# Row sums taken one image earlier, the shift mixed with the statistics, and whole-image loads

**Profile.** How to read it: one execution, slowest core, us unless ns; L and a number is a source line. 1 busy time by engine, 2 the same in 40 slices (tenths; PEclk the granted TensorE clock), 3 DMA queues, 4 the chain that set the end, 5 groups by cost and what they waited for, 6 DMA issues and landing times. The chain is left out here.

```text
span 754.5 us, 8013 instructions
## 1 busy us (share of the span) xinstructions
PE 717.4 (95%) x1848; PEld 321.0 (43%) x1848; DVE 710.9 (94%) x780; ACT 654.7 (87%) x990; POOL 393.4 (52%) x549
## 2 busy tenths in 40 slices
PE   2699999999999999999999999999999999999996
PEld 0344444444444444444444444444444444444442
DVE  5889999999999999999999999999999999999995
ACT  5688998888998888998888998888998898998872
POOL 1935556445556445555445555445555446555461
PEclk9999999999999999999999999999999999999999
DMA  9999999999999999999999999999999999998547
GB/s 357 428 412 404 421 415 422 416 418 417 421 406 424 404 429 419 417 407 423 403 428 423 422 415 406 429 421 408 424 408 426 412 421 399 419 420 359 251 178 324
DMA packets 28990, 302.84 MB, mean 401 GB/s; under 512 B 3344, under 2 KB 3984, under 8 KB 4624
## 3 DMA queue, kind: packets, MB, share of 16 engines
q1 hardware_dynamic: 13968, 151.00, 49.1%
q10 hardware_dynamic: 14976, 151.33, 47.7%
HBM read 151.32 MB, written 150.99 MB: 401 GB/s over the span
## 5 line engine op out<-in xcount | busy, mean ns | idle before, releaser
L667 PE MATMUL ps<-s_ring,w_scaled 128*128 128x512 f32 x1152 | 554.7, 608 | 0.4 <-issue 0.4
L242 ACT ACTIVATE junk<-x_slots,shift 128x1536 bf16<-128x1536 f32 x192 | 301.2, 1569 | 7.9 <-DMA x_slots<-in_x 1.8
L667 PEld LDWEIGHTS ps<-s_ring,w_scaled 128*128 128x128 f32 x1152 | 205.1, 191 | 211.3 <-issue 209.2
L292 ACT ACTIVATE x_slots<-ps,bias 128x1024 f32<-128x1024 f32 x189 | 204.9, 1100 | 13.6 <-PE ps L667 5.6
L501 DVE TENSOR_TENSOR s_ring<-s_ring,x_slots 128x1425 f32<-128x1425 f32 (+2 forms) x96 | 214.1, 2231 | 0.0
L490 DVE SCALAR_TENSOR_TENSOR s_ring<-x_slots 128x2976 f32<-128x2976 f32 x64 | 211.2, 3300 | 2.6 <-DMA x_slots<-in_x 2.6
L670 PE MATMUL ps<-x_slots,w_plus_eye 128*128 128x512 f32 x372 | 189.9, 592 | 0.0
L427 POOL TENSOR_TENSOR s_ring<-s_ring,edge 128x64 f32<-128x64 f32 x32 | 104.9, 3277 | 134.4 <-DVE s_ring L501 134.4
L523 DVE SCALAR_TENSOR_TENSOR x_slots<-ps,bias,x_slots 128x1024 f32<-128x1024 f32 x99 | 126.2, 1276 | 4.7 <-PE ps L667 4.7
L510 DVE SCALAR_TENSOR_TENSOR s_ring<-x_slots 128x3072 f32<-128x3072 f32 x32 | 109.9, 3434 | 0.5 <-DMA x_slots<-in_x 0.5
L670 PEld LDWEIGHTS ps<-x_slots,w_plus_eye 128*128 128x128 f32 x372 | 70.7, 190 | 88.9 <-issue 88.9
(11 more groups left out here) (52 smaller groups left out, 348.0 us busy)
## 6 DMA issues: line engine op xcount, KB each, us to landing
x_slots<-in_x SPq DMA_DIRECT2D x95, 1536.0 KB, 11.4
out<-x_slots ACTq DMA_DIRECT2D x95, 1536.0 KB, 11.5
x_slots<-in_x SPq DMA_DIRECT2D x2, 768.0 KB, 5.9
out<-x_slots ACTq DMA_DIRECT2D x3, 512.0 KB, 4.3
fc<-in_fc ACTq DMA_DIRECT2D x2, 64.0 KB, 8.9
mean_mix<-in_mean_mix ACTq DMA_DIRECT2D x1, 64.0 KB, 5.2
gcn_w<-in_gcn_w ACTq DMA_DIRECT2D x1, 64.0 KB, 14.1
eye<-in_eye ACTq DMA_DIRECT2D x1, 64.0 KB, 20.1
```

Source lines behind the costliest of these rows:

```text
L242: nc.scalar.activation(junk[:, :], x_third(t, 0, h * HPIX, HPIX), ACT.Square, bias=of(shift, t), accum_out=stat(t, SQUARES + h)).then_inc( ...
L292: nc.scalar.activation(x_chunk(t, q), ps_chunk(q), ACT.Identity, bias=of(bias, t)).then_inc(act_took, 1)
L667: last = nc.tensor.matmul(bank, w_scaled[t % 2][:, :], s_third(t, j, pixel, BANK), start=how != SEEDED, stop=how != MIXED, skip_group_chec ...
```

**Old kernel.**

- median of 3 runs: 756.0 us (755.76 to 756.82)
- profiled execution, its own time: 756.27 us
- its span: 754.5 us
- TensorE matmul busy: 717.4 us (95%)
- VectorE busy: 710.9 us (94%)
- ScalarE busy: 654.7 us (87%)
- GpSimd busy: 393.4 us (52%)
- bytes moved, mean rate: 302.84 MB, 401 GB/s
- granted TensorE clock: 0.999

**Task.**

```python
def _gn(v, G=32, eps=1e-5):
    g = v.reshape(B_, G, C_ // G, H_, W_)
    m = jnp.mean(g, axis=(2, 3, 4), keepdims=True)
    s = jnp.var(g, axis=(2, 3, 4), keepdims=True)
    return ((g - m) / jnp.sqrt(s + eps)).reshape(v.shape)
...
    y = x.mean(axis=(2, 3))
    y = jax.nn.sigmoid(jax.nn.relu(y @ w_fc1.T) @ w_fc2.T)
    xg = x * y[:, :, None, None]
...
    # edges: each pixel from the one above, the one on its left, and itself
    norm = dinv[src] * dinv[dst]
    xw = xf @ gcn_w
    msg = xw[:, src, :] * norm[None, :, None]
    agg = jax.vmap(lambda m: jax.ops.segment_sum(m, dst, num_segments=n))(msg)
    out = agg + gcn_b
...
    x = x + _L0_conv_ref(_gn(x), L0_conv_w_fc1, L0_conv_w_fc2, L0_conv_gcn_w, L0_conv_gcn_b)
```

**Patch.** The images from 2 on are loaded in one transfer each, which waits for all three stores of the image that held the slot before. On VectorE the sums of rows move from image t+1 to image t+2, the other steps are put in another order, and the addition of 1 to the exponential goes to ScalarE. The first row of the next image becomes a further column of the statistics' matmul, and the shift mix of its own is dropped from image 2 on. On ScalarE the last take and the last store of an image move behind the weights of the next. The parameters are loaded from SyncE's queue.

```diff
         def wait_x(engine, t, j):
-            engine.wait_ge(x_in[t % SLOTS][j], 16 * (t // SLOTS + 1))
+
+            if in_thirds(t):
+                engine.wait_ge(x_in_third[t][j], 16)
+            else:
+                engine.wait_ge(x_in[t % SLOTS], 16 * (t // SLOTS + (0 if in_thirds(t % SLOTS) else 1)))
...
-            def load(t, j):
+            def load(t):
                 if t >= SLOTS:
-                    sp.wait_ge(out_stored[j], 16 * (t - SLOTS + 1))
-                sp.dma_start(x_third(t, j, 0, TPIX),
-                             x_dram[t, :, j * TPIX:(j + 1) * TPIX]).then_inc(x_in[t % SLOTS][j], 16)
+                    for j in range(THIRDS):
+                        sp.wait_ge(out_stored[j], 16 * (t - SLOTS + 1))
+                sp.dma_start(x_third(t, 0, 0, PIX), x_dram[t, :, :]).then_inc(x_in[t % SLOTS], 16)
...
+                act.wait_ge(expz_ready, t + 1)
+                nc.scalar.activation(of(expz1, t), of(expz, t), ACT.Identity, bias=1.0).then_inc(expz1_ready, 1)
...
             for t in range(IMAGES):
                 soon, later = t + 1 < IMAGES, t + 2 < IMAGES
+                if t:
+                    take(t - 1, 8)
+                take_bias(t)
                 if soon:
-                    take(t, 0)
-                    seed(t, 3)
                     square(t + 1, 2)
+                if t:
+                    store(t - 1, 2)
+                take(t, 0)
+                seed(t, 3)
+                if soon:
                     square(t + 1, 3)
...
                     store(t, 1)
                     scale_weights(t + 1)
-                    take(t, 8)
                     if later:
                         square(t + 2, 1)
-                    store(t, 2)
-                    take_bias(t + 1)
...
             for t in range(LAST):
-                add_up(t + 1, 0)
-                sum_rows(t + 1)
-                start_top(t + 1)
+                add_left(t, 1, 0, TROWS)
                 take(t, 1)
+                if t == 0:
+                    sum_rows(1)
                 add_up(t + 1, 1)
                 add_up_and_left(t + 1)
                 take(t, 4)
+                start_top(t + 1)
                 take_var(t + 1)
+                if t + 2 < IMAGES:
+                    sum_rows(t + 2)
                 take_dev(t + 1)
                 refine_rstd(t + 1)
                 end_top(t + 1)
                 take(t, 7)
                 scale_gate(t + 1)
-                add_left(t + 1, 1, 0, TROWS)
+                if t + 2 < IMAGES:
+                    add_up(t + 2, 0)
...
             def mix_stats(t):
...
-                pe.wait_ge(rows_summed, 2 * (t + 1))
+                pe.wait_ge(rows_summed, 2 * t + (2 if t in (0, LAST) else 3))
...
-                nc.tensor.matmul(ps_mean[:, 0:STATS], mean_mix[:, :], stat(t, 0, STATS), start=True,
+                columns = STATS if t in (0, LAST) else STATS + 1
+                nc.tensor.matmul(ps_mean[:, 0:columns], mean_mix[:, :], stat(t, 0, columns), start=True,
                                  stop=True).then_inc(stats_mixed, 1)
...
-                if t + 2 < IMAGES:
-                    after[5, 1] = lambda: mix_shift(t + 2)
```

More of the change, by code:

```diff
@@ L121, in gated_grid_gcn @@
         first_rows_in = sem("first_rows_in")
-        x_in = [[sem(f"x_in{n}_{j}") for j in range(THIRDS)] for n in range(SLOTS)]
+        x_in_third = [[sem(f"x_in_third{n}_{j}") for j in range(THIRDS)] for n in range(2)]
+        x_in = [sem(f"x_in{n}") for n in range(SLOTS)]
         out_stored = [sem(f"out_stored{j}") for j in range(THIRDS)]
@@ L144, in gated_grid_gcn @@
         expz_ready = sem("expz_ready")
+        expz1_ready = sem("expz1_ready")
         gate_steps = sem("gate_steps")
@@ L169, in x_rows, with in_thirds @@
             return x_third(t, 0, row * W, n * W).rearrange("p (r w) -> p r w", w=W)
+        def in_thirds(t):
+            return t < 2
         def wait_x(engine, t, j):
-            engine.wait_ge(x_in[t % SLOTS][j], 16 * (t // SLOTS + 1))
+            if in_thirds(t):
+                engine.wait_ge(x_in_third[t][j], 16)
+            else:
+                engine.wait_ge(x_in[t % SLOTS], 16 * (t // SLOTS + (0 if in_thirds(t % SLOTS) else 1)))
         def s_third(t, j, first, n):
@@ L212, in _, with load_third @@
         def _(sp):
-            def load(t, j):
+            def load_third(t, j):
+                sp.dma_start(x_third(t, j, 0, TPIX),
+                             x_dram[t, :, j * TPIX:(j + 1) * TPIX]).then_inc(x_in_third[t][j], 16)
+            def load(t):
                 if t >= SLOTS:
-                    sp.wait_ge(out_stored[j], 16 * (t - SLOTS + 1))
-                sp.dma_start(x_third(t, j, 0, TPIX),
-                             x_dram[t, :, j * TPIX:(j + 1) * TPIX]).then_inc(x_in[t % SLOTS][j], 16)
+                    for j in range(THIRDS):
+                        sp.wait_ge(out_stored[j], 16 * (t - SLOTS + 1))
+                sp.dma_start(x_third(t, 0, 0, PIX), x_dram[t, :, :]).then_inc(x_in[t % SLOTS], 16)
             FIRST = TPIX // 2
             sp.dma_start(x_third(0, 0, 0, FIRST), x_dram[0, :, 0:FIRST]).then_inc(first_rows_in, 16)
-            sp.dma_start(x_third(0, 0, FIRST, TPIX - FIRST), x_dram[0, :, FIRST:TPIX]).then_inc(x_in[0][0], 16)
-            for n in range(1, IMAGES * THIRDS):
-                load(n // THIRDS, n % THIRDS)
+            sp.dma_start(x_third(0, 0, FIRST, TPIX - FIRST), x_dram[0, :, FIRST:TPIX]).then_inc(x_in_third[0][0], 16)
+            load_third(0, 1)
+            load_third(0, 2)
+            for dst, src in ((fc1, fc1_dram), (fc2, fc2_dram), (gcn_w, gcn_w_dram), (gcn_b, gcn_b_dram), (eye, eye_dram)):
+                sp.dma_start(dst[:, :], src).then_inc(params_in, 16)
+            for j in range(THIRDS):
+                load_third(1, j)
+            for t in range(2, IMAGES):
+                load(t)
         @block.scalar
@@ L227, in take_shift @@
             def take_shift(t):
-                act.wait_ge(shift_mixed, t + 1)
-                nc.scalar.activation(of(shift, t), mixed(t, MIXED_SHIFT), ACT.Identity,
+                if t < 2:
+                    act.wait_ge(shift_mixed, t + 1)
+                else:
+                    act.wait_ge(stats_mixed, t)
+                    act.wait_ge(var_ready, t)
+                nc.scalar.activation(of(shift, t), mixed(t, MIXED_SHIFT) if t < 2 else ps_mean[:, STATS:STATS + 1], ACT.Identity,
                                      scale=2.0 * PIX / W).then_inc(shift_ready, 1)
@@ L267, in exp_gate @@
                 nc.scalar.activation(of(expz, t), mixed(t, MIXED_GATE), ACT.Exp, scale=-1.0).then_inc(expz_ready, 1)
+                act.wait_ge(expz_ready, t + 1)
+                nc.scalar.activation(of(expz1, t), of(expz, t), ACT.Identity, bias=1.0).then_inc(expz1_ready, 1)
             def scale_weights(t):
-                act.wait_ge(gate_steps, t * 3 + 3)
+                act.wait_ge(gate_steps, t * 2 + 2)
                 if t >= 2:
@@ L305, in _ @@
             act.dma_start(mean_mix[:, :], mean_mix_dram).then_inc(mean_mix_in, 16)
-            for dst, src in ((fc1, fc1_dram), (fc2, fc2_dram), (gcn_w, gcn_w_dram), (gcn_b, gcn_b_dram), (eye, eye_dram)):
-                act.dma_start(dst[:, :], src).then_inc(params_in, 16)
             nc.scalar.preload_act_table_set("natural_log_exp_and_others")
@@ L312, in _ @@
             take_moments(0)
+            guess_rstd(0)
             take_shift(1)
-            guess_rstd(0)
             seed(0, 0)
@@ L317, in _ @@
             exp_gate(0)
-            square(1, 0)
             act.wait_ge(params_in, N_PARAMS)
             scale_weights(0)
+            square(1, 0)
             square(1, 1)
-            take_bias(0)
             for t in range(IMAGES):
                 soon, later = t + 1 < IMAGES, t + 2 < IMAGES
+                if t:
+                    take(t - 1, 8)
+                take_bias(t)
                 if soon:
-                    take(t, 0)
-                    seed(t, 3)
                     square(t + 1, 2)
+                if t:
[3 more added lines that the diff above has]
+                if soon:
                     square(t + 1, 3)
@@ L337, in _ @@
                     take_moments(t + 1)
+                    guess_rstd(t + 1)
                     if later:
                         take_shift(t + 2)
-                    guess_rstd(t + 1)
                     take(t, 6)
@@ L348, in _ @@
                     scale_weights(t + 1)
-                    take(t, 8)
                     if later:
                         square(t + 2, 1)
-                    store(t, 2)
-                    take_bias(t + 1)
-                else:
-                    take(t, 0)
-                    seed(t, 3)
+                else:
                     store(t, 0)
@@ L555, in scale_gate @@
             def scale_gate(t):
-                dve.wait_ge(expz_ready, t + 1)
```

(32 more changed lines are left out.)

**After the run.** Slower: a run takes 38.7% more time than it did.

| | before | after |
|---|---|---|
| median | 756.0 us (5 runs, 755.52 to 756.82) | 1049.68 us (5 runs, 1047.09 to 1050.13) |
| ratio | | 1.3872 [1.3857, 1.3888] |
| span of the profiled execution | 754.5 us | 1044.9 us |
| TensorE busy | 717.4 us | 782.0 us |
| VectorE busy | 710.9 us | 703.5 us |

The account below looks back on a forecast made before the run. TensorE set the pace at 22.65 us an image; the change closes a ring of 4.9, 6, 11.4 plus 3, and 6.0, about 31.3 us. 28 times 8.7 is 244 us on 756.0: about 1000 us, range 920 to 1070.

Parts of the forecast that it names:

- the ring: Store, whole-image load, row sum, gate and weights wait on each other in turn; about 31.3 us an image against 22.65.
- the 28 turns: The closed ring forms in 28 images, each 8.7 us longer: 244 us on top of 756.0.
- From the weights to the last store: ScalarE after the scaled weights: a square, last take, bias and another square ahead of the store, about 4.9 us.
- The store of 1536 KB: Last store of an image, 1.5 MB, estimated at 6 us from the 4.3 that 512 KB took.
- The load of 4.7 MB: Whole-image load behind that store: 11.4 us at 413 GB/s plus some 3 us of fixed time and sharing.
- From the row sum to the next weights: Deviation, refinement, gate and weights after the load: 6.0 us, from the row at 318.47 to 324.52.
- about 12 us for the dropped shift mixes: On TensorE, dropping 29 shift mixes with their weight loads would be worth about 12 us at best.
- VectorE leaves little room: VectorE, busy 21.97 of an image's 22.65 us, leaves room for little more than that gain.
- the other side: Whole-image loads land before VectorE asks for their first row; saved shift mixes give about 744 us; faster 0.02.

**Why the prediction was right, and where its terms were off.**

**The main cause.** It was predicted that the row sum (VectorE's sum over an image's first row) and the whole-image load close a ring: VectorE asks, while image t is mixed, for a row of image t+3, whose load can't start before the last store of image t-1. The runs show it. VectorE waits 241.7 us for loads in the row sums, and the chain runs store, load, row sum, gate, weights, store, at 32.89 us an image instead of 22.67. In the turn that was read closely the store and the load alone take 22.5 us. With the load back in thirds, each behind the store of its own third, and all else of the change kept, the kernel took 755.73 us. With only the first row in a transfer of its own, the whole-image transfers kept, it took 777.66 us. With three transfers of a third behind the same wait for all stores, and a reader that waits for all three, it took 1079.62 us in one run. So it is neither the size of one transfer nor the new order, but what has to be done before the row sum can read its first row: all three stores, and then the landing of the whole image. Both runs that opened the ring took away both waits at once, so no run shows what each is worth alone; in the run with three transfers the first third landed 11 us before the last, so the wait for the whole image alone is worth, by estimate, about as much as the ring is too long there (34.06 less 22.67 is 11.4 us). Whole-image loads alone, in the kernel before, cost 45.5 us; the sums moved ahead, with loads in thirds, cost nothing (ratio 0.9995); both together cost 294 us.

**Slower, about 1000 us, range 920 to 1070.** Measured 1049.68 us: the direction, the mechanism and the 28 turns held; the ring was forecast at 31.3 us and took 32.9. Its terms, in the turn from one image's scaled weights to the next's, at 419.59 to 452.54 us in the trace of the kernel after:

- From the weights to the last store: forecast 4.9 us, measured 2.7 (419.59 to 422.31). The forecast put a whole second square ahead of the store; the store started 0.12 us after that square began.
- The store of 1536 KB: forecast 6, measured 5.1.
- The load of 4.7 MB: forecast 14.4 (11.4 at 413 GB/s, and 3 for fixed time and sharing), measured 17.4. This is the term that was sized worst. In these 17.38 us the DMA engines moved 361 GB/s (6.3 MB: the load's 4.7 and about one store's 1.6), as the first store of the image being mixed is issued at 430.41 and runs beside the load. At 413 GB/s the 6.3 MB would have taken 15.2 us; the other 2.2 us are a lower rate, whose cause stays open.
- From the row sum to the next weights: forecast 6.0 us from the trace before, measured 7.6, of which 0.27 is the row sum itself, which the forecast did not count. TensorE had stood still ahead of this piece, and the forecast took the durations of a TensorE that never stops.

So the ring's length came out close partly by luck: two terms were together 3.1 us too long, two together 4.6 us too short, and a slower TensorE, worth about 2.0 us a turn as shown below, stood in none of them.

The TensorE lines of the last piece, in the kernel after, and ScalarE's line that makes the weights:

```profile
446.05 0.58 PE L667 MATMUL ps_gate<-pooled,fc 128*128 128x1 f32 x2 [8.14 <-DVE pooled L575]
446.50 2.06 PE L696 MATMUL ps<-s_ring,w_scaled 128*128 128x512 f32 x2
...
450.10 1.10 PE L696 MATMUL ps<-s_ring,w_scaled 128*128 128x512 f32 x2
```

```profile
452.15 0.39 ACT L298 ACTIVATE w_scaled<-gcn_w,scale 128x128 f32<-128x128 f32 x1
```

The first and the last step of the same piece with the loads back in thirds, where TensorE doesn't stop:

```profile
322.25 0.28 PE L660 MATMUL ps_gate<-pooled,fc 128*128 128x1 f32 x2
```

```profile
326.37 0.39 ACT L291 ACTIVATE w_scaled<-gcn_w,scale 128x128 f32<-128x128 f32 x1
```

The window of four microseconds in the piece of the kernel after (busy by engine, clock, DMA share, GB/s):

```profile
446.00:450.00 4.00, 3.95 (x8) 1.97 (x8) 2.84 (x2) 1.10 (x2) 1.12 (x4) 0.52 0.00 0
```

After 8.14 us of waiting the granted clock is 0.52, close to the lower level of 1.2 GHz, and a pair of matmuls that takes 1.10 us at the full clock (450.10) takes 2.06 us (446.50). The matmuls from 446.50 on stand between the two small matmuls of the gate, so the slow clock is in the ring. The Trainium skill, "TensorE: Matmul & The Clock Gate", section "What's actually happening", says that the clock gate has these two levels and falls to the lower one when TensorE has been idle; the trace agrees, with 0.52 behind the wait. From the gate's first matmul to the ready weights it is 6.49 us here (446.05 to 452.54) and 4.51 us with the loads in thirds (322.25 to 326.76). The clock is a follower here, since it falls while TensorE waits for the load (0.51 from 443.00 to 444.84, with no matmul running); it is worth about 2.0 us in a step that is 10.2 us longer.

**The gain that was forecast as a bound, about 12 us for the dropped shift mixes.** It isn't there even with the loads back in thirds, which opens the ring: 22.50 us an image against 22.65. TensorE's busy time in the window of one image fell by 0.35 us, but VectorE fills 21.75 of the 22.50 us, and the second image starts 3.7 us later (55.08 against 51.37), which eats most of the 4.7 us that the others gain. The prediction's remark that VectorE leaves little room fits this, but the DMA engines leave none either: their share in the window is 1.00 at 408 GB/s. An image's load and store are 9.4 MB, and at 429 GB/s, the rate in the stretch from 318.47 to 324.52 us of the kernel before, they take 22.0 us by estimate. No run sets the two apart. 12 us as the price of the other side was too high.

**What to carry to other kernels.**

When a consumer is moved one step earlier and its load is made one step coarser, write out the ring: which store frees the slot, when that store is issued, how long store and load take, how much of it must land before the first byte may be read, and when that byte is asked for. The earlier consumer alone cost nothing here (755.73 us, with the loads in thirds), the coarser load alone 45.5 us, both together 294 us, and the busy shares don't show it, since every engine is idle in turn. The Trainium skill, "DMA: Bandwidth & Descriptors", section "Rules for kernel authors", advises to coalesce many small transfers into a large one, and names transfers under 64 KB as mostly overhead. The thirds here carry 1536 KB each: joining them gained some in the closed ring (1049.68 us against 1079.62 in one run), and cost 45.5 us in the kernel before, where a load that waits for the last of three stores starts later than one that waits for the first. The Trainium skill, "Perfetto Trace Analysis", section "DMA Optimizations", says that splitting into smaller chunks may let some start sooner. The runs agree where each third waits for its own store (755.73 us); three thirds behind all three stores, waited for together, took 1079.62 us.

**What the runs showed of the hardware.**

A transfer of 48 KB on SyncE's queue took 18.8 us from issue to landing (the median) where the large transfer issued ahead of it took 18.7 us, and 1.9 us once when no load was under way, so a small transfer on a busy queue isn't quick because it is small. A store of 1536 KB landed in 5.1 us when no load ran beside it (issued at 422.31 in the kernel after), in 15.8 us beside a whole-image load (issued at 430.41), and in 11.5 us in the kernel before, where the DMA engines had a share of 1.01. A store that stands behind a square of 1.57 us in ScalarE's program was issued 0.12 us after the square began (422.31 against 422.19), and not at its end. Loads and stores together moved 417 GB/s in the windows before, and 361 GB/s from the issue of one whole-image load to its landing, with a store beside it for most of that time.
